# An attention layer over 65 entity tiles: other segments, guards by one-row products, spreads and turns by transposing, 12 tiles summed by adding DMAs, the end in halves

## The edit

The segments become 2, 6, 10, 21 and 26 tiles, with other leads, shares of ScalarE and pieces of the mask's load. The entity scores come in two parts (39 and 26 tiles) rather than three. Rows that were spread by a diagonal on VectorE and a product with ones are spread by transposes of a broadcast column on TensorE. The guard's own product reads one partition (`beta_row`, copied from PSUM by ScalarE) rather than a diagonal of 128; it is made for 25 tiles rather than 34. The turns of the sums are transposes. 12 tiles of the last segment aren't multiplied with ones: DMAs add their `probs` into four accumulators in SBUF, and those are multiplied with ones before the end. The last steps go in halves; the power of -0.5 moves from GpSimd to ScalarE (Ln, Exp) with one correcting step on VectorE. The diff's core:

```diff
@@ -21,24 +21,28 @@
 STRETCH = 65.0 / 64.0
 FAR = 2.0 ** 40
 NO_ENTITY = 1.0e30
-SEGMENTS = [5, 5, 10, 20, 25]
-ON_ACT = [1, 1, 1, 0.75, 0.4]
-LEADS = [2, 2, 3, 5]
-ROW_TILES = [5, 5, 10, 8, 6]
-T_TILES = [0, 20, 40]
+SEGMENTS = [2, 6, 10, 21, 26]
+ON_ACT = [0.7, 1, 1, 0.8, 0.5]
+LEADS = [1, 4, 2, 5]
+ROW_TILES = [2, 4, 10, 6, 3]
+T_TILES = [0, 39]
+T_AT = [0, 26]
 T_BLOCK = 16
-ENT_AFTER_PIECE = [0, 0, 4]
+CUTS = [2, 4, 10, 19, 26, 33, 38]
+ENT_AFTER_PIECE = [0, 1]
 BANK = 512
 Z_SLOTS = 3
 RING = 8
-RELU_AHEAD = 3
-GUARD_STEPS = 5
-BETA_AT = 3
+RELU_AHEAD = 2
+GUARD_STEPS = 4
+BETA_AT = 2
 EVICT_AT = 1
 SUMS_AT = 4
 JOIN_AT = 5
-ENT_SUM_AT = 48
+ENT_SUM_AT = 51
 LAG = 2
+ADDED_PAIRS = [2, 3, 4, 6, 7, 8]
+ACCUMULATORS = 4
...
@@ -88,13 +92,13 @@
             PAIR.append(pairs + i // 2)
             SLOT.append(PAIR[-1] % (RING // 2) * 2 + i % 2)
         pairs += -(-SEGMENTS[s] // 2)
-    PIECES = []
-    for c in range(NCHUNK):
-        sizes = [2, 2, 1] if c == 0 else [3, 2] if (c + 1) * CHUNK in FIRST else [5]
-        for n in sizes:
-            at = PIECES[-1][1] if PIECES else 0
-            PIECES.append((at, at + n))
+    cuts = sorted(set(range(0, KT + 1, CHUNK)) | set(FIRST) | set(CUTS))
+    PIECES = list(zip(cuts, cuts[1:]))
     PIECE_OF = [next(q for q, (at, end) in enumerate(PIECES) if at <= k < end) for k in range(KT)]
+    FIRST_PAIR = PAIR[FIRST[S - 1]]
+    ADDED = [k for k in range(FIRST[S - 1], KT) if PAIR[k] - FIRST_PAIR in ADDED_PAIRS]
+    SUM_BASE = S + 1
+    assert SUM_BASE + 2 * ACCUMULATORS <= FIRST[S - 1]
     ENDS_PAIR = [k + 1 == KT or PAIR[k + 1] != PAIR[k] for k in range(KT)]
 
     nc = bass.Bass("TRN2", target_bir_lowering=False)
...
@@ -191,6 +190,8 @@
             half = probs[:, q // 2, q % 2 * BANK:(q % 2 + 1) * BANK]
             return half.rearrange("p (b f) -> p b f", f=F)
         num = num_seg[:, 0]
+        p_sums = [mask[:, at:at + 2].bitcast(F32).rearrange("p t n -> p (t n)")
+                  for at in range(SUM_BASE, SUM_BASE + 2 * ACCUMULATORS, 2)]
         h, e_h, y, res = (spare(q) for q in range(4))
         half_stats, mean_var = spare(4)[:, :, 0:6], spare(4)[:, :, 6:8]
 
...
@@ -279,8 +279,8 @@
                 MAXED[(s, i // 2)] = count
 
         TILE, S8, LARGEST, BETA, SUMS, ENT = range(6)
-        USES = [(S8, 0), (LARGEST, 0)]
-        BETA_USES = {max(FIRST[s] - LEADS[s - 1] + BETA_AT, FIRST[s - 1]): s for s in WITH_ROW}
+        USES = [(S8, 0), (LARGEST, 0), (BETA, 0)]
+        BETA_USES = {min(FIRST[s] - LEADS[s - 1] + BETA_AT, FIRST[s] - 1): s for s in range(1, S)}
         for k in range(KT):
             s = SEG[k]
             USES.append((TILE, k))
...
             for q, (at, end) in enumerate(PIECES):
                 c, i = at // CHUNK, at % CHUNK
                 pool.dma_start(mask[:, at:end, :], adj[c, :, i:i + end - at, :]).then_inc(adj_in[q], 16)
-            nc.gpsimd.memset(minus_half[:], -0.5).then_inc(pool_consts, 1)
-            pool.wait_ge(guard_step, GUARD_STEPS * S)
+            pool.wait_ge(beta_made, S)
             sum_tiles()
 
-            pool.wait_ge(pool_consts, 3)
-            pool.wait_ge(var_made, 1)
-            nc.gpsimd.tensor_tensor(stat[:, 1, :], stat[:, 0, :], minus_half[:], ALU.pow).then_inc(rstd_made, 1)
+            for n, k in enumerate(ADDED):
+                pool.wait_ge(probs_made, k + 1)
+                to = p_sums[n % ACCUMULATORS]
+                if n < ACCUMULATORS:
+                    pool.dma_start(to, probs[:, SLOT[k]]).then_inc(den_added[n % ACCUMULATORS], 16)
+                else:
+
+                    pool.wait_ge(den_added[n % ACCUMULATORS], 16 * (n // ACCUMULATORS))
+                    pool.dma_start(to, probs[:, SLOT[k]], accum_op=ALU.add).then_inc(den_added[n % ACCUMULATORS], 16)
...
             def keep_beta_row(s, slot):
 
-                act.wait_ge(beta_spread, WITH_ROW.index(s) + 1)
-                nc.scalar.activation(beta_row[P // 2:P, :], z[P // 2:P, slot, 0], ACT.Copy).then_inc(beta_row_made, 1)
-
-            def evict(s):
-
-                act.wait_ge(probs_used, PAIR[FIRST[s + 1] - 1] + 1)
-
+                act.wait_ge(beta_spread, s + 1)
+                if s == 0:
+                    act.wait_ge(setup_pe, 3)
+                if s >= 2:
+
+                    act.wait_ge(z_made, FIRST[s - 2] + ROW_TILES[s - 2])
+                    if s - 2 in WITH_ROW:
+                        act.wait_ge(beta_in[s - 2], 16 * HALVES)
+                nc.scalar.activation(beta_row[P // 2:P, s % 2], z[P // 2:P, slot, 0], ACT.Copy).then_inc(beta_row_made, 1)
+
+            def evict_acc(s):
+
+                act.wait_ge(weighed, s + 1)
                 if s > 0:
                     act.wait_ge(sums_turned, s)
-                if s + 1 < S:
-                    nc.scalar.activation(acc_sb[:], acc[:], ACT.Copy).then_inc(acc_evicted, 1)
+                nc.scalar.activation(acc_sb[:], acc[:], ACT.Copy).then_inc(acc_evicted, 1)
+
+            def evict_den(s):
+
+                act.wait_ge(probs_used, PAIR[FIRST[s + 1] - 1] + 1)
+                if s > 0:
+                    act.wait_ge(sums_turned, s)
                 nc.scalar.activation(den_sb[:], acc_den[:], ACT.Copy).then_inc(den_evicted, 1)
 
             def keep_sums(s, slot):
@@ -425,15 +442,20 @@
                                      z[:, slot, 1].rearrange("p (c q w) -> p c q w", c=CB, q=4)[:, :, :, 0], ACT.Copy
                                      ).then_inc(sums_kept, 1)
 
+            for c in range(2):
+                act.dma_start(a_in[:, c:c + 1], a[c * F:(c + 1) * F, :]).then_inc(small_in[1 + c], 16)
+            nc.scalar.preload_act_table_set("natural_log_exp_and_others")
             act.wait_ge(dve_consts, 1)
             nc.scalar.activation(act_warm[:], ones[:, 0:1], ACT.Exp)
             act.wait_ge(s8_spread, 1)
             nc.scalar.activation(s8_row[:], scores(0), ACT.Copy).then_inc(s8_kept, 1)
 
             act.wait_ge(s8_kept, 1)
-            for u in range(2, RELU_AHEAD):
-                relu(u)
+            for u in range(RELU_AHEAD):
+                if USES[u][0] == TILE and BY_ACT[USES[u][1]]:
+                    relu(u)
             for u, (kind, q) in enumerate(USES[:-1]):
+                evicts = kind == TILE and SEG[q] > 0 and q == FIRST[SEG[q]] + EVICT_AT
                 if kind == TILE:
                     exponential(q, u % Z_SLOTS)
                 elif kind == BETA:
@@ -441,19 +463,26 @@
                 elif kind == SUMS:
                     keep_sums(q, u % Z_SLOTS)
 
+                if evicts:
+                    evict_acc(SEG[q] - 1)
                 if u + RELU_AHEAD < len(USES):
                     next_kind, next_q = USES[u + RELU_AHEAD]
                     if next_kind == TILE and BY_ACT[next_q]:
                         relu(u + RELU_AHEAD)
-                if kind == TILE and SEG[q] > 0 and q == FIRST[SEG[q]] + EVICT_AT:
-                    evict(SEG[q] - 1)
+                if evicts:
+                    evict_den(SEG[q] - 1)
                 if kind == TILE and q == FIRST[S - 1] + JOIN_AT - 2:
 
                     act.wait_ge(scale_args, 1)
                     nc.scalar.activation(scale[:], scale[:], ACT.Exp).then_inc(scale_made, 1)
-            evict(S - 1)
-            act.wait_ge(h_made, 1)
-            nc.scalar.activation(e_h, h, ACT.Exp).then_inc(elu_made, 1)
+            evict_den(S - 1)
+            for part in range(2):
+                act.wait_ge(h_made, part + 1)
+                nc.scalar.activation(e_h[:, in_part(part)], h[:, in_part(part)], ACT.Exp).then_inc(elu_made, 1)
+            act.wait_ge(var_made, 1)
+            nc.scalar.activation(stat[:, 1, :], stat[:, 0, :], ACT.Ln).then_inc(log_made, 1)
+            act.wait_ge(log_made, 1)
+            nc.scalar.activation(stat[:, 1, :], stat[:, 1, :], ACT.Exp, scale=-0.5).then_inc(rstd_made, 1)
 
         @block.tensor
         def _(pe):
...
+                mm = pe.matmul(aux[:, (c + 1) * F:(c + 2) * F], a_in[:, c:c + 1].broadcast_to([F, P]), w_t[:],
+                               start=True, stop=True)
             mm.then_inc(setup_pe, 1)
 
             pe.wait_ge(wa_made, 1)
             pe.wait_ge(dve_consts, 3)
             for half in range(HALVES):
-                pe.matmul(z[:, Z_SLOTS - 1, half], score_weights[0:1, :], beta_diag[0:1, 0, 0:BANK], start=True, stop=True)
-            pe.matmul(acc_den[:], score_weights[0:1, :], beta_diag[0:1, 0, 0:BANK], start=True, stop=True
+                pe.matmul(z[:, Z_SLOTS - 1, half], score_weights[0:1, :], beta_row[0:1, 0, :], start=True, stop=True)
+            pe.matmul(acc_den[:], score_weights[0:1, :], beta_row[0:1, 0, :], start=True, stop=True
                       ).then_inc(setup_pe, 1)
 
             def spread_min(part, slot):
 
                 pe.wait_ge(t_step, T_STEPS[part + 1])
-                pe.matmul(z[:, slot, 0, 0:P], ones[:], t_scratch(SCRATCH[part])[:, 0:P], start=True, stop=True
```

(142 more changed lines are left out.)

42 lines of the change are left out of this document (19 added, 23 removed).

## The computation

```python
def layer(x, adj, ent, W, a):                       # x, ent: 8192 x 64; adj: 8192 x 8192, 0 or 1
    a1, a2 = a[:64, 0], a[64:, 0]
    scores = ((x @ W) @ a1)[:, None] + ((ent @ W) @ a2)[None, :]
    e = jnp.where(scores > 0, scores, 0.2 * scores)
    e = jnp.where(adj > 0, e, -9e15)
    attention = softmax(e, axis=1)
    h = elu(attention @ ent + x)
    return layernorm(x + h)                         # eps 1e-5, no weights
```

## Where the time went without the edit

| | us |
|---|---|
| median of 3 runs | 215.14 (215.02 to 216.08) |
| time of the profiled execution | 216.01 |
| its span on the slowest core (210.5 to 214.5 on the 8) | 214.5 |
| TensorE matmuls busy | 172.9 |
| VectorE busy | 142.5 |
| ScalarE busy | 131.3 |
| first score of a tile starts at | 28.92 |
| TensorE busy from 100 to 200 | 99.74 of 100 |
| TensorE busy from 80 to 100 (granted clock 0.83) | 16.30 of 20 |

### Profiler output for the unedited kernel

How to read it: one execution, slowest core, us unless ns; L and a number is a source line. 1 busy time by engine, 2 the same in 40 slices (tenths; PEclk the granted TensorE clock), 3 DMA queues, 4 the chain that set the end, 5 groups by cost and what they waited for, 6 DMA issues and landing times.

```text
span 214.5 us, 2983 instructions; the slowest of 8 cores (210.5 to 214.5 us)
## 1 busy us (share of the span) xinstructions
PE 172.9 (81%) x862; PEld 49.9 (23%) x862; DVE 142.5 (66%) x273; ACT 131.3 (61%) x134; POOL 24.8 (12%) x39
## 2 busy tenths in 40 slices
PE   0416169699798997699999999999999999999600
PEld 0202022112431331212242212122422221121300
DVE  3388783899698799796745895539265865333582
ACT  2000639868298767168888897896675769674110
POOL 4960000000000000000000000588000000000003
PEclk9999859979999999579999999999999999999975
DMA  2999999999999999999992000000000000000001
GB/s 36 182 158 199 207 169 193 216 188 162 171 172 159 183 184 159 179 164 174 175 166 51 5 2 0 0 10 2 0 3 0 0 0 0 3 3 0 0 0 49
DMA packets 3800, 19.96 MB, mean 93 GB/s; under 512 B 650, under 2 KB 712, under 8 KB 2760
## 3 DMA queue, kind: packets, MB, share of 16 engines
q0 software_dynamic: 2736, 17.04, 47.5%
q1 hardware_dynamic: 1048, 2.74, 4.9%
HBM read 36.49 MB, written 0.26 MB: 171 GB/s over the span
## 4 chain that ended last, share of the span: by engine, by line
PE 62%; DVE 17%; issue 8%; DMA 8%; POOLq 1%; another core or an unknown queue 1%; DVEq 1%; POOL 1%
PE acc L546 25%; PE z L527 14%; PE acc_den L560 13%; DMA mask<-adj 7%; PE z L532 5%; DVE largest L721 3%; DVE mask L705 3%; DVE t_max L738 2%; PE z L500 2%; PE z L568 2%; DVE largest L725 1%; DVE beta_diag L263 1%; POOLq L109 1%; DVE t_raw L648 1%
## 5 line engine op out<-in xcount | busy, mean ns | idle before, releaser
L546 PE MATMUL acc<-probs,ent_sb 128*64 128x512 f32 x260 | 69.5, 627 | 1.1 <-ACT acc_sb L417 1.0
L392 ACT ACTIVATE z<-s_row,t 128x1024 f32<-128x1024 f32 x45 | 50.1, 1114 | 15.6 <-DVE t_max L738 12.8
L399 ACT ACTIVATE probs<-z,t 128x1024 f32<-128x1024 f32 x45 | 49.5, 1106 | 15.7 <-PE z L532 11.8
L769 DVE SCALAR_TENSOR_TENSOR probs<-s_row,t_neg,z 128x1024 f32<-128x1024 f32 x20 | 25.6, 1280 | 33.0 <-PE z L527 19.5
L527 PE MATMUL z<-mask,score_weights 128*128 128x512 bf16 x130 | 39.4, 397 | 6.0 <-DVE beta_diag L263 5.9
L560 PE MATMUL acc_den<-probs,ones 128*1 128x512 f32 x260 | 35.7, 598 | 0.0
L402 ACT ACTIVATE probs<-probs,t_col 128x1024 f32<-128x1024 f32 x20 | 22.9, 1144 | 13.7 <-DVE probs L769 13.7
L705 DVE TENSOR_SCALAR mask<-mask,w_col 128x1024 bf16<-128x1024 bf16 x65 | 28.3, 481 | 3.2 <-DMA mask<-adj 2.9
L721 DVE TENSOR_TENSOR largest<-largest,mask 128x2048 bf16<-128x2048 bf16 (+1 forms) x24 | 27.7, 1153 | 0.6 <-DVE mask L705 0.3
L546 PEld LDWEIGHTS acc<-probs,ent_sb 128*64 128x64 f32 x260 | 14.2, 137 | 33.2 <-issue 33.2
L532 PE MATMUL z<-beta_diag,ones_bf 128*128 128x512 bf16 x68 | 21.7, 402 | 0.0
(11 more groups left out here) (106 smaller groups left out, 108.9 us busy)
## 6 DMA issues: line engine op xcount, KB each, us to landing
mask<-adj POOLq DMA_DIRECT2D x8, 1280.0 KB, 68.4
mask<-adj POOLq DMA_DIRECT2D x6, 512.0 KB, 32.3
mask<-adj POOLq DMA_DIRECT2D x4, 768.0 KB, 51.5
ent_sb<-ent SPq DMA_DIRECT2D x2, 640.0 KB, 9.7
ent_sb<-ent SPq DMA_DIRECT2D x1, 800.0 KB, 12.6
x_sb<-x SPq DMA_DIRECT2D x1, 256.0 KB, 7.3
mask<-adj POOLq DMA_DIRECT2D x1, 256.0 KB, 15.2
out<-probs SPq DMA_DIRECT2D x1, 256.0 KB, 2.0
```

What stands on the lines that cost most here:

```text
L392: nc.scalar.activation(scores(u % Z_SLOTS), s8_row[:], ACT.Relu, bias=t_8[:, k:k + 1]).then_inc(relu_made, 1)
L399: ins = nc.scalar.activation(probs[:, SLOT[k]], scores(slot), ACT.Exp, bias=t_2[:, k:k + 1])
L546: mm = pe.matmul(acc[half * F:(half + 1) * F, :], ent_sb[:, k, :], probs[:, SLOT[k], half_cols(half)], start=(k == FIRST[s]), stop=(k == F ...
L769: nc.vector.scalar_tensor_tensor(out=probs[:, SLOT[k]], in0=s8_row[:], scalar=t_neg8[:, k:k + 1], in1=scores(Z_OF[k]), op0=ALU.max, op1=AL ...
```

## On the chip

Run time went down by 4.4%.

The changed kernel takes 205.93 us (median of 4 runs, 204.73 to 207.33) against 215.56 us for the kernel before in the same runs: ratio 0.9556, 95% interval 0.948 to 0.9632, 9.6 us less. It lies inside the range, 2.2 us above the time predicted. The profiled execution took 204.73 us, with a span of 203.2 us on its slowest core. It was the fastest of the four, and the profiled one of the kernel before (216.01 us) was above its median, so the two traces differ by 11.3 us where the medians differ by 9.6.

A forecast was written before the change was run, and what follows sets the result against it. TensorE was taken to bound most of the changed stretch, VectorE and the guard before 30 us and around 85 us. Terms: TensorE -11, start +1, stall -2, end -1.5, ScalarE +2, stated sum -11.5 us: 203.7 us, range 197.5 to 210.5.

The forecast's parts named there:

- the terms on TensorE: Pairs of sums, guard products, turns and guard spreads on TensorE, together predicted at -11 us.
- the allowance for ScalarE: Last segment: ScalarE takes half of the tiles twice, near TensorE's new pace, and gives back about +2 us.
- the term for the stall: Segment 2 follows sooner; the 3.7 us stall before the fourth segment's guard, with slow-clock matmuls behind it, shrinks: -2 us.
- Six pairs of sums off TensorE, two groups more for the accumulators: Products with ones: six pairs less, two groups of about 1.0 us more for four accumulators, -3.9 us.
- Turns of the sums at half the cost: Turning the sums, some 2.1 us a segment, estimated at half as transposes: -5 us over five segments.
- The guard's product in 25 tiles rather than 34: Guard's product on TensorE falls from 34 tiles to 25, at about 0.45 us a tile: -4 us.
- Three more spreads of a guard: Three more guard spreads on TensorE, eight small products each, cost about +1.8 us.
- A later start by 1 us: Start: 39 entity scores rather than 20, less spreads leaving VectorE and three fewer masks before the first guard: +1 us.
- The end: End: GpSimd's 1.98 us power becomes two short ScalarE and three VectorE steps; with the halves, -1.5 us.
- The strongest way to a slower kernel, late adding DMAs: Last segment waits for `probs` slots held by late adding DMAs; with a later start 219 us; chance of slower 0.09.

## Looking back

### Why the prediction came near, and which of its steps missed

The prediction said 203.7 us by a sum of -11.5 us (its terms as written add to -11.6); it was 205.9 us, -9.6. The direction and the range held, but the total hides two errors of opposite sign: the terms on TensorE were too large (-9.1 us with the allowance for ScalarE, where the stretch in which TensorE matters gave -5.6), and the term for the stall was too small (-2, measured -6.2). That they nearly cancelled is luck.

**The main cause of the measured outcome** is in two halves. (1) The new order of work (segments of 2, 6, 10, 21, 26 tiles and what goes with them) lets VectorE begin the masks and maxima of the fourth segment sooner, at 49.8 us rather than 61.0: the guard of the third segment is reduced at 47.6 us rather than 56.0 (means over the cores), and the guard of the fourth at 81.7 rather than 87.9. TensorE's wait for it fell from 3.7 to 1.1 us on the slowest core, and it keeps 2.4 GHz behind it, where it ran at 1.2 GHz for part of the time before (granted 0.66 of full speed from 85 to 95 us, now 1.00). Of the gain from tile 15 to 20 an estimate of 2.5 us is the clock: the kernel before took 19.8 us there in the mean of its eight cores and 17.3 on the two that kept the full clock, the changed one 13.6 on all. At tile 20 the gain is 5.3 us. With the old order of work put back and everything else of the change kept, the kernel took 210.44 us and reached tile 20 at 101.8 us, no sooner than the kernel before (101.2). Which part of the order does it isn't told apart, except that the two parts of entity scores alone don't: added to the old order they gave 213.22 us. (2) From tile 20 on TensorE's removed work counts, though not all of it: 90.7 us to the last product against 96.3, of which the run with the old order kept all (90.5). TensorE's own work there fell by 8.1 us, but it now waits 2.6 us, nearly all for ScalarE, where it waited 0.2. Leaving out the adding DMAs alone cost 2.3 us, ordinary products for the turns of the sums 1.8 us; these two sizes are smaller than their runs' intervals would settle, and rest on the pace of the tiles in the traces. About 1.4 us of the 5.6 are left for the cheaper guard products, by subtraction.

Point by point:

- *Six pairs of sums off TensorE, two groups more for the accumulators: -3.9 us.* TensorE's own work did fall so, but with it ScalarE becomes the limit: a pair takes 3.08 us where TensorE has 2.84 us of work, since ScalarE's three passes a pair follow each other without a gap. Six pairs gained 4.1 us, the accumulators' products gave back 1.7. The prediction had a term of +2 us for ScalarE, so the two together (-1.9) came near the measured -2.3.
- *Turns of the sums at half the cost: -5 us.* Half was right (0.96 against 1.89 us a turn). The failed step is that all five were counted on the path: the first two fall into a stretch where the guards set the time, and ordinary turns cost 1.8 us in all by the times, 1.8 for the third and fourth together and under 0.5 for the fifth in the trace. It is one of the two largest oversized terms. The Trainium skill, "TensorE: Matmul & The Clock Gate", section "Terms", calls the transposing mode four times faster for float32; in this trace four such products with 128 columns take 0.50 us rather than 0.99, a factor of two, and the measurement decides.
- *The guard's product in 25 tiles rather than 34: -4 us.* Also counted on the path throughout; from tile 20 on the change has 7 such tiles where the kernel before had 14, and even those 7 fewer brought nothing that shows, since with the old order (14 of them) the stretch took 90.5 us and with the new 90.7 (the two differ in ScalarE's shares too). What I hadn't seen is that the two products now run side by side: 0.32 us a tile instead of 0.52, of which the score's products ahead of them take back 0.1 (0.54 us rather than 0.44). Made to share partitions they took 0.63 us and the kernel 216.39 us. The Trainium skill, "TensorE: Matmul & The Clock Gate", section "Why this matters for your kernels", says that products with few rows run concurrently when each lies in its own group of 32 partitions, and that one alone is no faster; the pair here agrees with the first (rows 64 and 96), and alone it was slower (0.31 us against about 0.22 of the 128-row score product in a run).
- *Three more spreads of a guard: +1.8 us.* Each takes 0.35 us of TensorE when it runs at 2.4 GHz (129.29 to 129.64), so about 1 us, part of it in idle time.
- *A later start by 1 us.* The first score starts at 29.85 rather than 28.92 us on the slowest cores, but only 0.3 us later in the mean of the eight, less than the cores differ among themselves. It needs the short first segment: with two parts of entity scores and a first segment of five tiles the first score came at 33.8 us.
- *The stall and the slow clock behind it: -2 us.* This is the step that failed by size on the other side: -6.2 us from tile 15 to tile 20. The trace showed an idle of 3.7 us; the matmuls at half speed behind it, nearly as much again on the slowest core (21.3 us from tile 15 to 20, against 16.7 and 17.8 on the two cores at full clock), were named but not summed, and the first segments' shift was taken as small. Some 0.5 us of the 6.2 are the cheaper guard products of five tiles.
- *The end: -1.5 us.* Measured -0.1. The power moved from GpSimd saved 0.7 us and the halves 0.4, but eight scalings of 64 columns take 1.87 us where one instruction over 512 took 0.69; I had not counted them.
- *The strongest way to a slower kernel, late adding DMAs.* It didn't happen: they land after 4.9 us.

### What to carry to other kernels

Before summing the work that a change takes off the busiest engine, divide the span by what sets the pace in each part: here a cheaper turn of the sums was worth 0.4 us or less before tile 20 and its full 0.93 us behind it (the third and fourth), and of all the work taken off TensorE behind tile 20 (8.1 us) 5.6 us reached the time, since ScalarE was nearly full. A stall of the matmul engine is worth its idle time and the slower products that follow it, and it is removed where the chain that causes it begins, here at the guards of the segments ahead of it. Once work is taken off one engine, look at the start-to-start pace of the next one: it may already be full, and thinning it can expose a chain on a third.

### What the runs showed of the hardware that I had not expected

- Two bfloat16 products of one row each, on partitions 64 and 96 and into different PSUM banks, take 0.32 us together at 2.4 GHz; when the second reads partitions 64 to 127 the two take 0.63 us, more than two products of 128 rows (0.44 to 0.54 us). So in this stream a thin product alone is dearer than a full one, and the two full products ahead of a thin pair take 0.54 us rather than 0.44.
- ScalarE's instructions of 1.10 to 1.14 us follow each other at 1.03 us from start to start, which is the rate to compare with another engine's.
- The DMAs from SBUF to SBUF of 512 KB in float32 (4 plain copies and 8 adding) land 4.9 us after their issue (median of the 12) and slow neither ScalarE (1114 ns for its exponential in the changed kernel and before 1106) nor TensorE (622 ns for its product with the entities and before 627); GpSimd's issue of one takes 0.88 us, of a plain copy 0.53 us.
- VectorE's `tensor_scalar` over 64 columns with two per-partition scalars costs about 0.23 us each, eight of them 1.87 us.
